# A graph layer's middle stage: residual and biases added by TensorE, rectification on ScalarE, the one-hot's numbers in PSUM

## The edit

The row of numbers is copied once into the PSUM bank pc, and the one-hots' comparison reads it there. A new step on TensorE (base) begins the result bank of a block's 128 rows with a product of a row of ones and the row of both biases, adds xn @ W_r.T to the left half and, by products with the identity, x and xn to the right half. It runs at tiles 29 and 31 of the block itself; the root product ran at tiles 1 and 2 of the next block. ScalarE rectifies the left half into SBUF, and VectorE adds the right half to it. The three VectorE operations before it and the two of residual() go. The row x for the next block is loaded once base has read the old one, behind the store of y.

```
-        xr, xn2, xT2, pq, qb, aggS, r0, x1, yr = (work[:, n * 512:(n + 1) * 512] for n in range(9))
+        xr, xn2, xT2, pq, qb, aggS, rl, x1, yr = (work[:, n * 512:(n + 1) * 512] for n in range(9))
...
@@ sync, stage3
-                if not (isinstance(b, int) and b >= NB - 1):
-                    sp.wait_ge(s["r0_made"], b + 1)
-                    block_io(sp, x, xr, b + 1, s["xr_loaded"], False)
                 if not is_int(b, 0):
                     sp.wait_ge(s["y_made"], d + 1)
                     block_io(sp, y_rows, yr, d, s["y_stored"], True)
+                if not (isinstance(b, int) and b >= NB - 1):
+                    sp.wait_ge(s["based"], b + 1)
+                    block_io(sp, x, xr, b + 1, s["xr_loaded"], False)
@@ scalar
-                wait(act, s["r0_made"], b)
+                wait(act, s["based"], b)
...
+            def rectified(d):
+                act.wait_ge(s["o_made"], d + 1)
+                wait(act, s["x1_made"], d)
+                nc.scalar.activation(pair(rl), pd[:, 2:4, 0:D], ACT.Relu).then_inc(s["rl_made"], 1)
...
                 take_strip(b, 0, u)
+                if not first:
+                    rectified(b - 1)
                 block_xnT(b)
@@ tensor
-            def product(a, w, at, d, h):
+            def product(a, w, at, d, h, last=False):
                 for c in range(C):
                     ins = mm(pd[:, 2 + h, at:at + D], a[:, c * BN + h * P:c * BN + (h + 1) * P], w[:, c, :],
-                             start=a is xT2 and c == 0, stop=a is not xT2 and c == C - 1, skip_group_check=True)
+                             start=False, stop=last and c == C - 1, skip_group_check=True)
                 return ins
 
-            def root_product(d, h):
+            def base(d, h):
                 wait(pe, s["x1_made"], d)
+                if h == 0:
+                    pe.wait_ge(s["xn2_ready"], d + 1)
+                o = pd[:, 2 + h, :]
+                mm(o, ones[0:1, :], blo_b[0:1, :], start=True, stop=False, skip_group_check=True)
                 product(xT2, wrT, 0, d, h)
+                n = TAILS[h] if is_int(d, NB - 1) else P
+                mm(o[0:n, D:2 * D], ident[0:n, 0:n], xr[0:n, h * D:(h + 1) * D], start=False, stop=False, skip_group_check=True)
+                ins = mm(o[0:n, D:2 * D], ident[0:n, 0:n], xn2[0:n, h * D:(h + 1) * D], start=False, stop=False,
+                         skip_group_check=True)
+                if h == 1:
+                    ins.then_inc(s["based"], 1)
...
-            DENSE = {1: (root_product, 0, 1), 2: (root_product, 1, 1), 3: (mixed_product, 0, 1),
-                     4: (mixed_product, 1, 1), 12: (neighbour_product, 0, 1), 13: (neighbour_product, 1, 1),
-                     16: (queries, 0, 0), 17: (queries, 1, 0), 24: (normalizers, 0, 0), 25: (normalizers, 1, 0)}
+            DENSE = {1: (mixed_product, 0, 1), 2: (mixed_product, 1, 1), 12: (neighbour_product, 0, 1),
+                     13: (neighbour_product, 1, 1), 16: (queries, 0, 0), 17: (queries, 1, 0), 24: (normalizers, 0, 0),
+                     25: (normalizers, 1, 0), 29: (base, 0, 0), 31: (base, 1, 0)}
@@ vector
             V.memset(msgs[:, :, PARTS * D:SLOT], 1.0).then_inc(s["ones_set"], 1)
...
+            V.tensor_copy(pc[:, 0, 0:WIN + STRIP], iota_f[:, :]).then_inc(s["iota_placed"], 1)
+            dve.wait_ge(s["iota_placed"], 1)
...
-                V.tensor_tensor(oh[:, slot:slot + m, :], bc(iota_f[:, c0:c0 + WIN], m), where, ALU.is_equal)\
+                V.tensor_tensor(oh[:, slot:slot + m, :], bc(pc[:, 0, c0:c0 + WIN], m), where, ALU.is_equal)\
                     .then_inc(s["oh_ready"], 1)
...
             def middle(d):
 
-                dve.wait_ge(s["o_made"], d + 1)
-                V.tensor_tensor(pair(aggS), pd[:, 2:4, 0:D], bc(bl_b[:, :], 2), ALU.add).then_inc(s["g1_made"], 1)
-                dve.wait_ge(s["g1_made"], d + 1)
-                dve.wait_ge(s["r0b_made"], d + 1)
-                V.scalar_tensor_tensor(out=aggS, in0=aggS, scalar=0.0, in1=r0, op0=ALU.max, op1=ALU.add)\
-                    .then_inc(s["x1a_made"], 1)
-                dve.wait_ge(s["x1a_made"], d + 1)
+                dve.wait_ge(s["rl_made"], d + 1)
                 wait(dve, s["x1_stored"], 16 * d)
                 wait(dve, s["y_made"], d)
-                V.tensor_tensor(pair(x1), pair(aggS), pd[:, 2:4, D:2 * D], ALU.add).then_inc(s["x1_made"], 1)
+                V.tensor_tensor(pair(x1), pair(rl), pd[:, 2:4, D:2 * D], ALU.add).then_inc(s["x1_made"], 1)
...
-            def residual(b):
-
-                dve.wait_ge(s["xn2_ready"], b + 1)
-                wait(dve, s["x1a_made"], b)
-                V.tensor_tensor(r0, xr, xn2, ALU.add).then_inc(s["r0_made"], 1)
-                dve.wait_ge(s["r0_made"], b + 1)
-                V.tensor_tensor(pair(r0), pair(r0), bc(bo_b[:, :], 2), ALU.add).then_inc(s["r0b_made"], 1)
```

More of the change, by code:

```diff
@@ L118, in build_layer @@
         work = sb("work", [P, 9 * 512])
-        bl_b, bo_b, gamma_b, beta_b = sb("bl_b", [P, D]), sb("bo_b", [P, D]), sb("gamma_b", [P, D]), sb("beta_b", [P, D])
+        blo_b, gamma_b, beta_b = sb("blo_b", [P, 2 * D]), sb("gamma_b", [P, D]), sb("beta_b", [P, D])
         M_s, KS_s = sb("M_s", [P, C, D]), sb("KS_s", [P, C, P])
@@ L237, in build_layer @@
         pd = ctx.enter_context(nc.psum_tensor("pd", [P, 4, 512], F32))
-        names = """waits_taken iota_set iota_float mask_step wk_loaded consts_set ident_set raw_padded raw_loaded raw_float raw_turned raw_taken
+        names = """waits_taken iota_set iota_float iota_placed mask_step wk_loaded consts_set ident_set raw_padded raw_loaded raw_float raw_turned raw_taken
             flag_a flag_sum flag_added flag_set w_loaded biases_loaded wlr_turned wlr_taken bias1_set
@@ L246, in build_layer @@
             xr_loaded xn2_ready xt2_turned xt2_ready q_made eq_made phq_made nrm_made nrm_eps nrm_rec qhat_made
-            cnt_max cnt_rec r0_made r0b_made o_made g1_made x1a_made x1_made d_bn d_mv d_rstd d_stats
+            cnt_max cnt_rec based o_made rl_made x1_made d_bn d_mv d_rstd d_stats
             y_made yt_turned yt_ready x1_stored y_stored
@@ L523, in _ @@
             edge_list(dst)
-            for t, v in ((bl_b, b_l), (bo_b, bo), (gamma_b, gamma), (beta_b, beta)):
+            for t, v in ((blo_b[:, 0:D], b_l), (blo_b[:, D:2 * D], bo), (gamma_b, gamma), (beta_b, beta)):
                 sp.dma_start(t[:, :], v.partition_broadcast(P)).then_inc(s["biases_loaded"], 16)
@@ L1003, in neighbour_product @@
                 pe.wait_ge(s["agg_taken"], d + 1)
-                ins = product(aggS, wlT, 0, d, h)
+                ins = product(aggS, wlT, 0, d, h, True)
                 if h == 1:
@@ L1049, in stage3 @@
                 if is_int(b, NB):
-                    for part in (root_product, mixed_product):
-                        for h in range(2):
-                            part(b - 1, h)
+                    for h in range(2):
+                        mixed_product(b - 1, h)
                     turn_sums(b - 1, 1 - u)
@@ L1078, in stage3 @@
                         ins.then_inc(s["batch_used"], 1)
+                if last_block:
+                    for h in range(2):
+                        base(b, h)
             over_blocks(pe, stage3)
@@ L1307, in _ @@
             if_general(dve, general_dve)
+            dve.wait_ge(s["iota_float"], 1)
+            dve.wait_ge(s["raw_taken"], 2 * NG)
+            dve.wait_ge(s["p1_stats"], NQ + 1)
             dve.wait_ge(s["xn_stored0"], quad_dmas(NQ, 0))
@@ L1310, in _ @@
             V.memset(msgs[:, :, PARTS * D:SLOT], 1.0).then_inc(s["ones_set"], 1)
-            dve.wait_ge(s["iota_float"], 1)
-            dve.wait_ge(s["raw_taken"], 2 * NG)
-            dve.wait_ge(s["p1_stats"], NQ + 1)
+            V.tensor_copy(pc[:, 0, 0:WIN + STRIP], iota_f[:, :]).then_inc(s["iota_placed"], 1)
+            dve.wait_ge(s["iota_placed"], 1)
             def one_hots(b, q):
@@ L1411, in stage3 @@
                     middle(d)
-                residual(b)
                 if not is_int(b, 0):
```

## What the kernel has to compute

```
xn  = layernorm(x)
agg = segment_sum(xn[src], dst) / max(counts, 1)
gnn = relu(agg @ W_l.T + b_l + xn @ W_r.T) + xn
q   = elu(xn @ wq + bq) + 1                    # k, v alike, 8 heads
mix = (q @ kv) / (q . k_sum + 1e-6) @ wo + bo  # kv, k_sum: sums over all rows
x1  = x + gnn + mix
out = x1 + layernorm(ffn(layernorm(x1)) + layernorm(x1))   # ffn: two experts of 8
```

## The kernel as it stood

| | |
|---|---|
| median of 3 runs | 2998.41 us (2996.05 to 2999.78) |
| profiled execution, its span | 2995.67 us, 2994.2 us |
| GpSimd busy, of the span | 1703.5 us, 57% |
| TensorE busy | 1998.9 us, 67% |
| VectorE busy | 1566.0 us, 52% |
| ScalarE busy | 867.3 us, 29% |
| chain that ended last, by line | POOL ring L638 51%, issue 17%, PE pd L1116 9% |
| VectorE in the middle stage, both operands in SBUF, mean of one: | |
| one-hot of 4 tiles, of 5 tiles (L1323; six and two a block) | 690 ns, 832 ns |
| residual and bias (L1374, L1376), rectified sum (L1357) | 685, 694, 693 ns |
| strip joins (L1332, L1335 twice) | 688, 423 ns |
| query features, their normalisation (L1381, L1391) | 684, 694 ns |

### Its profile

The page is one execution under the profiler, slowest core; times in us unless marked ns, Lnnn a source line. Parts: engine busy times, 40 slices in busy tenths (PEclk is TensorE's granted clock), DMA queues, the critical chain, the costliest instruction groups (busy, mean ns, idle before and its releaser), DMA issues.

```text
span 2994.2 us, 36137 instructions
## 1 busy us (share of the span) xinstructions
PE 1998.9 (67%) x10270; PEld 1540.2 (51%) x10270; DVE 1566.0 (52%) x3558; ACT 867.3 (29%) x2055; POOL 1703.5 (57%) x1705
## 2 busy tenths in 40 slices
PE   7896565555555555556555556555565569999998
PEld 6774343344344334334434434433443469999997
DVE  7884544444444454444444445444444457777777
ACT  4552211211111121111121112111111145555564
POOL 2226777777777777777777777777777700000000
PEclk9997776777777777777677777777767789999999
DMA  5333443443444444344344344444434422212212
GB/s 153 114 113 100 123 121 115 123 123 112 123 123 115 119 121 118 115 122 122 112 123 123 111 122 123 119 116 122 122 112 123 116 66 78 69 63 74 73 63 66
DMA packets 192237, 326.99 MB, mean 109 GB/s; under 512 B 32703, under 2 KB 138216, under 8 KB 192200
## 3 DMA queue, kind: packets, MB, share of 16 engines
q0 software_dynamic: 80160, 219.14, 25.2%
q1 hardware_dynamic: 111624, 107.01, 11.4%
q10 hardware_dynamic: 416, 0.39, 0.1%
HBM read 275.21 MB, written 51.20 MB: 109 GB/s over the span
## 4 chain that ended last, share of the span: by engine, by line
POOL 51%; PE 20%; issue 17%; DVE 6%; DMA 2%; ACT 2%; POOLq 1%; ACTq 0%; DVEq 0%; SPq 0%
POOL ring L638 51%; PE pd L1116 9%; PE pa L1101 5%; PE pc L1101 4%; DMA ring<-xn_table,idxb 2%; DVE bst L1164 1%; ACT yT L651 1%; DVE yT L1202 1%; DVE nv L1186 1%; DMA yT<-in_x 1%; PE pa L1074 0%; PE pa L1075 0%; POOLq L634 0%; DVE yT L1208 0%; DVE nh L1190 0%
## 5 line engine op out<-in xcount | busy, mean ns | idle before, releaser
L638 POOL DMA_INDIRECT ring<-xn_table,idxb x1661 | 1642.3, 989 | 510.8 <-issue 500.4
L1074 PE MATMUL pa<-ring,ohh 128*128 128x256 f16 x1661 | 542.3, 340 | 907.1 <-DMA ring<-xn_table,idxb 832.0
L1074 PEld LDWEIGHTS pa<-ring,ohh 128*128 128x128 f16 x1661 | 194.3, 117 | 1090.5 <-issue 632.2
L1075 PE MATMUL pa<-ring,ohh 128*128 128x257 f16 x1661 | 552.4, 346 | 0.0
L1332 DVE TENSOR_TENSOR ring<-ring 64x514 f32<-64x514 f32 x49 | 33.8, 690 | 586.3 <-ACT ring L737 586.3
L737 ACT ACTIVATE ring<-pa 128x257 f32<-128x257 f32 x196 | 74.3, 379 | 917.9 <-PE pa L1075 917.2
L990 PE MATMUL pd<-mats,work 128*128 128x256 f32 x784 | 314.0, 544 | 0.9 <-DVE work L1349 0.9
L1116 PE MATMUL pd<-parts 128*128 128x256 f32 (+1 forms) x1568 | 312.3, 283 | 1.8 <-DVE parts L1516 1.8
L1323 DVE TENSOR_TENSOR ohh<-iota_f,edges 128x512 f16<-128x512 f32 (+1 forms) x391 | 272.1, 725 | 11.2 <-PE pa L1075 2.5
L1116 PEld LDWEIGHTS pd<-parts 128*128 128x128 f32 (+1 forms) x1568 | 253.4, 188 | 10.3 <-DVE parts L1516 2.4
L1075 PEld LDWEIGHTS pa<-ring,ohh 128*128 128x128 f16 x1661 | 197.1, 119 | 101.9 <-issue 42.9
(11 more groups left out here) (193 smaller groups left out, 3334.5 us busy)
## 6 DMA issues: line engine op xcount, KB each, us to landing
ring<-xn_table,idxb POOLq DMA_INDIRECT x1661, 2.8
yT<-in_x SPq DMA_DIRECT2D x24, 512.0 KB, 4.1
xn_table<-ring SPq DMA_DIRECT2D x24, 512.0 KB, 4.8
work<-in_x SPq DMA_DIRECT2D x48, 256.0 KB
x_rows<-work SPq DMA_DIRECT2D x48, 256.0 KB
y_rows<-work SPq DMA_DIRECT2D x48, 256.0 KB
work<-y_rows SPq DMA_DIRECT2D x24, 512.0 KB, 4.2
work<-x_rows SPq DMA_DIRECT2D x24, 512.0 KB, 3.9
```

The costliest lines, as they stand in the source:

```text
L638: pool.indirect_dma_start(out=msgs[:, k, 0:PARTS * D], out_offset=None, in_=xn_table[:, :], in_offset=bass.IndirectOffsetOnAxis(ap=idxb[:, ...
L1074: mm(pa[:, t % 2, 0:D], oh[:, slot, :], msgs[:, k, 0:D], start=begins, stop=False, skip_group_check=True)
L1075: ins = mm(pa[:, t % 2, 0:D + 1], oh[:, slot, :], msgs[:, k, D:2 * D + 1], start=False, stop=ends, skip_group_check=True)
```

## Timing with the edit

The kernel now needs 1.6% less time.

The changed kernel takes 2950.51 us (median of 6 runs, 2945.69 to 2953.24) against 2999.1 us (6 runs, 2996.05 to 3001.28) for the kernel before: 48.6 us less, a ratio of 0.9838 with a 95% interval of 0.9826 to 0.9851. The forecast was 2,943 us, 2,930 to 2,964. The profiled executions differ by 43.0 us in span (2994.2 and 2951.2). VectorE runs four operations a block fewer, not five: ahead of the sum that stays only two go (L1354 and L1357 before), with the two of residual(); its instructions fell from 3558 to 3363.

The account below looks back on a forecast made before the run. GpSimd's 1661 gathers were taken to bound the middle stage. Taking 51 to 58 us of their lengthening off the end, with start and tail changing by about 1 us, gave 2,943 us, range 2,930 to 2,964.

Parts of the forecast that it names:

- a gather is long when it starts while VectorE is inside an operation with both operands in SBUF: Middle stage: such a gather waits for about the rest of the VectorE operation; an undisturbed one takes 0.94 to 0.95 us.
- 51 to 58 us off the gathers: Middle stage: the part of the gathers' lengthening that the change should take off the end of the kernel.
- 0.73 to 0.83 of 70 us: Middle stage: share removed of all lengthening, about 0.042 us x 1661 gathers, some 1.4 us in each of 49 blocks.
- about four fifths belonged to what goes: Middle stage, blocks read: share of lengthening from the 11 VectorE operations a block that leave or get a PSUM operand.
- about 2,130: Length in us of the middle stage, where the change acts and GpSimd's gathers set the pace.
- Start and tail change by about 1 us: Before and behind the middle stage: the change alters these parts of the kernel by only about 1 us.
- some 3 us in idle time: TensorE, each block: six added float32 products take some 3 us in its idle time and should not reach GpSimd.
- The way to slower: Late x load delays ScalarE's and TensorE's ring release, some 1 us per block; PSUM operand frees nothing: 3,045 us; slower 0.02.

## Review

### Why the prediction was right, and where it was off

**The main cause, shown.** The kernel became 48.6 us shorter because GpSimd's 1661 gathers became shorter: 1642.3 to 1592.7 us, 49.6 us, in the middle stage whose pace they set. The prediction said that a gather is long when it starts while VectorE is inside an operation with both operands in SBUF, and the runs bear it out: before, 250 of the 251 gathers of 1.0 us or more start inside one. (A gather that starts in its first 0.043 us, or with less than about 0.18 us of it left, stays under 1.0 us.) In the changed kernel the one-hot takes as long as before (719 ns, before 725) and only its row of numbers lies in PSUM: of 133 gathers that start in one none is long, where 108 of 147 were. With the one-hots put back to SBUF alone the kernel took 2982.6 us instead of 2950.5, and 62 of 91 were long again. With the one-hots moved to PSUM alone, VectorE's other work untouched, none of 171 was long, and the kernel took 2968.6 us where the kernel before, timed beside it, took 3006.6 (ratio 0.9879 [0.9864, 0.9894]). So what paid is not the time saved on VectorE: its busy time fell by 124 us in the whole change, and hardly at all (1566.0 to 1562.2 us) where the one-hots' operand alone moved. The rest of the gain came from the operations that left VectorE, by the same way: without the one-hots' part the gathers took 1612.8 us instead of 1642.3, their idle time stayed at 510.7 us, and the kernel gained 0.71%. The Trainium skill, page "SBUF — State Buffer", section "Who interferes with whom", has the rule: a VectorE instruction with two SBUF inputs contends with a GpSimd instruction that reads SBUF, one with at most one SBUF input, outside its two-port modes, doesn't. By that rule, the traces agree, before and after: of the gathers that start in other operations with one operand in PSUM 0 of 20 and 0 of 24 are long, and of those in the strip joins and query features, with both in SBUF, 70 of 79 and 76 of 84.

**The size of the relief.** The prediction took 51 to 58 us off the gathers, as 0.73 to 0.83 of 70 us. Measured: 72.2 us of lengthening before, 23.1 after, a share of 0.68. The step that was a little off is "about four fifths belonged to what goes", read from a few blocks. Over all blocks the operations that went or got a PSUM operand held 50.3 of 71.6 us, 0.70 (one-hots 31.4, rectified sum 8.7, residual 7.6, bias 2.6). The strip joins and query features kept theirs: 21.3 us before, 22.4 after, though their share moved (the joins from 7.5 to 10.4 us, the normalisation from 11.9 to 7.5), as gathers now start elsewhere in them. (The stage runs 2,148 us from the first gather to the last, not about 2,130; nothing hangs on it.)

**The tail.** "Start and tail change by about 1 us" was the step that failed. The start moved by 0.1 us; the tail grew by 6.7 us, from 603.0 to 609.7. The prediction put base into TensorE's idle time at tiles 29 and 31, and overlooked that the last block has 29 tiles: there base runs behind the last tile, 8.75 us at a granted clock of 0.63, with the mixed product waiting for it. The root product, which stood there before, took 1.89 us. Without the last block's base the stretch from the last gather to the reduction over y took 20.0 us, with it in two earlier waits 19.3, against 27.6 in the changed kernel and 20.7 before. From the last gather to the end of the kernel it was 602.8 and 602.1 us, 603.0 before. The kernels' times (2952.1 and 2953.5 us) don't show the gain: their gathers took 962 and 964 ns instead of 959.

**TensorE's new work.** The six products a block were foreseen as some 3 us in idle time; they were busy for 289.7 us, 5.9 us a block. TensorE's busy time rose by 209.8 us, as its other products took less (the granted clock of the middle stage was 0.76, before 0.74). In the middle stage this cost the pace nothing: GpSimd's idle time before the gathers is 510.7 us, before 510.8.

**The way to slower**, a late load of x that holds up the ring, didn't come. ScalarE does wait for that load, 322.0 us in 48 waits, and the lead of the block's xn over its first use on TensorE fell from 23.4 to 11.4 us (medians; 18 and 10 tiles). But the least was still 8.1 us; GpSimd waited 7.0 us for TensorE in all (1.5 before) and 4.3 us for ScalarE's indices (8.8 before).

**Why the total was still within the range.** The two errors, 49.6 instead of about 55 us gained and 6.7 instead of 1 lost, add to some 11 us in the profiled executions, where the span fell by 43.0 us; the medians fell by 48.6 us. Taken off the 2998.4 us before, both lie within 2,930 to 2,964. That the medians came out 5.6 us nearer to the forecast than the profiled executions is not explained: single executions of either kernel scatter by several us.

### What to carry to other kernels

Where GpSimd's indirect gathers set the pace, look in the timeline at which VectorE operation each long gather starts in; moving one operand of a frequent two-SBUF operation into a free PSUM bank can pay without shortening any engine's work, and a sum done by accumulating products takes others away. When work is moved to a place named by a loop index, look at the last, shorter iteration: here what fell behind its end lay on the path to the end, while the same place cost nothing in the other iterations.

### What the runs showed of the hardware that was not expected

- The order of starting decides, and both sides can wait. In the trace before, each of the 250 long gathers that start inside an operation with both operands in SBUF takes 946 ns plus the rest of that operation less 0.123 to 0.132 us. The 42 gathers that start in such an operation's first 0.043 us are not longer; there the operation is, by 29 to 80 ns.
- The gather's part is short. Of the operations that start inside a running gather, the 26 that do so in its first 0.026 us are longer by 11 to 32 ns, and the 587 later ones by at most 8 ns (all against the median of their kind). So a gather of 946 ns cost a VectorE operation 0.08 us at most, while a VectorE operation of 0.69 us cost a gather up to half a microsecond.
- The cost of the moved TensorE work went with the granted clock. Behind idle stretches of 4.20 and 2.20 us the last block's base ran 8.75 us at a granted clock of 0.63, between the levels of 1.2 and 2.4 GHz. With base in two earlier waits, between idle stretches of 1.1 to 1.6 us, the granted clock was 1.00 (2.4 GHz), and a base step took about 3 us. At tiles 18 and 21 an idle stretch of 1.41 us stood ahead of it too, TensorE was then busy throughout, and yet the granted clock was 0.52 (close to 1.2 GHz). So the idle stretch just ahead doesn't decide it alone, and what does stays open.
- Whether single executions scatter more when many two-SBUF operations are left is not shown. With the one-hots in SBUF they lay within 2968.28 to 2990.55 us and, for the kernel before in the later runs, 2994.43 to 3010.14; the changed kernel lay within 2945.69 to 2953.24, but the kernel before in its first six runs within 2996.05 to 3001.28.
- In the three kernels that changed only the last block's base, an undisturbed gather took 949 ns against 946 in the other four. Why was not settled.
